# Writing out the gate layer's ScalarE, VectorE and TensorE programs without a loop

## What was changed

The three programs ask `pairs` for thirteen written-out rounds, which is all of them, and `rounds` then makes no loop. SyncE's and GpSimd's programs keep theirs. `Windows` (for VectorE here) and `Slots` now load their word once for eight and four pairs in written-out code too. Other layers' programs are not touched.

```diff
     for i in range(static):
         yield i
-    with eng.Fori(static, n) as i:
-        yield i
+    if static < n:
+        with eng.Fori(static, n) as i:
+            yield i
...
-    def __init__(self, k, eng, lag):
-        self.k, self.eng, self.lag = k, eng, lag
+    def __init__(self, k, eng, lag, unrolled=False):
+        self.k, self.eng, self.lag, self.unrolled = k, eng, lag, unrolled
 
     def __call__(self, u, j):
-        place = 0 if isinstance(u, int) else j % WORD
+        place = j % WORD
+        if isinstance(u, int):
+            place = (u - self.lag) % WORD if self.unrolled else 0
...
-    def __call__(self, u, j):
-        place = 0 if isinstance(u, int) else j % SLOTS
+    def __init__(self, k, eng):
+        self.k, self.eng = k, eng
+
+    def __call__(self, s):
+        place = s % SLOTS
         if place == 0:
-            self.word = self.eng.value_load(self.k.slot_row[0:1, bass.DynSlice(u - self.lag, 1)], ...
+            self.word = self.eng.value_load(self.k.slot_row[0:1, s:s + 1], ...
...
-                for u, i, j in pairs(act, slots=GRING):
+                for u, i, j in pairs(act, slots=GRING, static=NG // GRING):
...
-                there = Windows(k, dve, 3)
+                there = Windows(k, dve, 3, True)
...
-                for u, i, j in pairs(dve, slots=GRING):
+                for u, i, j in pairs(dve, slots=GRING, static=NG // GRING):
...
-                chosen = Slots(k, pe, 2)
+                chosen = Slots(k, pe)
...
-                for u, i, j in pairs(pe, slots=GRING):
+                for u, i, j in pairs(pe, slots=GRING, static=NG // GRING):
...
-                        segment(u - 2, (j - 2) % GRING, chosen(u, j))
+                        segment(u - 2, (j - 2) % GRING, chosen(u - 2))
...
-                    segment(s, s, chosen(s + 2, 0))
+                    segment(s, s, chosen(s))
```

More of the change, by code:

```diff
@@ L225 @@
 class Slots:
-    def __init__(self, k, eng, lag):
-        self.k, self.eng, self.lag = k, eng, lag
-    def __call__(self, u, j):
-        place = 0 if isinstance(u, int) else j % SLOTS
+    def __init__(self, k, eng):
+        self.k, self.eng = k, eng
+    def __call__(self, s):
+        place = s % SLOTS
         if place == 0:
-            self.word = self.eng.value_load(self.k.slot_row[0:1, bass.DynSlice(u - self.lag, 1)], min_val=0, max_val=2 ** (SLOT * SLOTS) - 1)
+            self.word = self.eng.value_load(self.k.slot_row[0:1, s:s + 1], min_val=0, max_val=2 ** (SLOT * SLOTS) - 1)
         return self.eng.snap((self.word >> (SLOT * place)) & (2 ** SLOT - 1)).with_bounds(min_val=0, max_val=GRING - 1)
```

## What the kernel has to compute

```python
ei = jnp.concatenate([x[src], edge_attr], axis=-1)        # 80000 x (256 + 64)
core = jnp.maximum(ei @ W1 + b1, 0.0) @ W2 + b2
gate = jax.nn.sigmoid(ei @ Wg + bg)
msg = gate * core
agg = jax.ops.segment_sum(msg, dst, num_segments=x.shape[0])
```

## Where the time went without the edit

| | |
|---|---|
| median of three runs | 4310.2 us |
| the profiled execution's own time | 4293.98 us |
| its span in the trace | 4292.2 us |
| TensorE matmul busy | 3696.5 us (86%) |
| VectorE busy | 2942.1 us (69%) |
| ScalarE busy | 1709.9 us (40%) |
| GpSimd busy | 2477.0 us (58%) |
| instruction queues q14, q8 | 207 and 46 packets, 1.70 and 0.75 MB |

### Its profile

One profiled execution on the slowest core, in us unless ns is written; L12 is line 12 of the kernel. 1 busy time (PEld: TensorE's weight loads), 2 busy tenths in 40 slices (PEclk: granted clock), 3 DMA queues, 4 the chain that ended last, 5 costly groups with the idle time before them and its releaser, 6 DMA issues. The chain is left out here.

```text
span 4292.2 us, 99058 instructions
## 1 busy us (share of the span) xinstructions
PE 3696.5 (86%) x19251; PEld 3121.0 (73%) x19252; DVE 2942.1 (69%) x9798; ACT 1709.9 (40%) x5137; POOL 2477.0 (58%) x2653
## 2 busy tenths in 40 slices
PE   8999999899999999776777777738999999999995
PEld 6777777677777777665556656525989888989884
DVE  5544444566666666877778777777877777777777
ACT  1111111221122121864555555564555555555552
POOL 7777777457777775007777777603444444444442
PEclk9999999999999999987999999978999999999996
DMA  8888877357777875013333333304655555555551
GB/s 252 260 249 246 244 235 234 99 164 232 233 235 235 236 232 174 1 24 99 106 106 106 106 107 106 88 1 141 172 164 164 163 156 163 163 164 164 164 163 51
DMA packets 435368, 687.09 MB, mean 160 GB/s; under 512 B 72912, under 2 KB 331179, under 8 KB 435115
## 3 DMA queue, kind: packets, MB, share of 16 engines
q0 software_dynamic: 142048, 415.74, 35.2%
q1 hardware_dynamic: 247995, 227.86, 17.2%
q10 hardware_dynamic: 45072, 41.05, 2.8%
HBM read 630.27 MB, written 54.08 MB: 159 GB/s over the span
## 5 line engine op out<-in xcount | busy, mean ns | idle before, releaser
L268 POOL DMA_INDIRECT l_rows<-p_table,l_idx x626 | 593.9, 949 | 665.0 <-ACT l_idx L255 562.1
L268 POOL DMA_INDIRECT l_rows<-x_table,l_idx x664 | 629.6, 948 | 261.7 <-issue 174.0
L275 DVE TENSOR_SCALAR l_hot<-iota,rel_t 128x128 f32<-128x128 f32 (+1 forms) x2664 | 676.9, 303 | 71.6 <-issue 65.1
L268 POOL DMA_INDIRECT l_rows<-h_table,l_idx x626 | 598.8, 957 | 203.1 <-issue 157.9
L268 POOL DMA_INDIRECT l_rows<-in_x,l_idx x626 | 593.3, 948 | 194.8 <-issue 189.9
L283 DVE TENSOR_TENSOR agg<-agg,l_seg 128x257 f32 (+1 forms) x1328 | 553.4, 417 | 194.8 <-issue 134.2
L1847 PE MATMUL l_p_core<-w,l_hidT 128*128 128x256 f32 x2504 | 593.6, 380 | 0.0
L1319 PE MATMUL l_seg<-l_rows,l_hot 128*128 128x257 f32 x1328 | 381.7, 413 | 207.8 <-DVE agg L283 181.4
L1847 PEld LDWEIGHTS l_p_core<-w,l_hidT 128*128 128x128 f32 x2504 | 477.2, 191 | 64.1
L536 PE MATMUL l_prod<-we,l_attr 128*128 128x256 f32 x1878 | 462.0, 383 | 4.6 <-issue 4.6
L836 PE MATMUL l_prod<-we,l_attr 128*128 128x256 f32 x1878 | 457.9, 380 | 0.0
(11 more groups left out here) (332 smaller groups left out, 7734.6 us busy)
## 6 DMA issues: line engine op xcount, KB each, us to landing
l_attr<-in_ea SPq DMA_DIRECT2D x626, 192.0 KB, 3.4
e_table<-l_made ACTq DMA_DIRECT2D x313, 128.0 KB
l_made<-e_table SPq DMA_DIRECT2D x313, 128.0 KB
l_attr<-in_ea SPq DMA_DIRECT2D x626, 64.0 KB
l_rows<-x_table,l_idx POOLq DMA_INDIRECT x664
l_rows<-in_x,l_idx POOLq DMA_INDIRECT x626, 4.1
l_rows<-h_table,l_idx POOLq DMA_INDIRECT x626
l_rows<-p_table,l_idx POOLq DMA_INDIRECT x626
```

What stands on the lines that cost most here:

```text
L268: nc.gpsimd.indirect_dma_start(rows[:, j, e, :], None, table, bass.IndirectOffsetOnAxis(idx[:, j, e:e + 1], 0)).then_inc(gathered[j], 16)
L275: last = nc.vector.tensor_scalar(hot[:, j, e, :], k.iota[:, :], col(k.rel_t, s * G + e), None, ALU.is_equal)
```

## Forecast, written ahead of the run

The prediction took TensorE to bound the kernel where the change acts. Removing loop edges (49 us) and slower pace (18 us) was to return 67 us, giving 4246 us, 8 times in 10 between 4230 and 4264 us.

## Timing with the edit

New time over old: 0.9838, so faster.

The changed kernel took 4240.11 us (median of four runs, 4237.37 to 4241.92) against 4309.7 us before: a ratio of 0.9838 with a 95% interval of 0.9821 to 0.9855, so it is faster by 1.6%. That lies inside the predicted 4230 to 4264 us. The profiled execution took 4238.49 us, its span is 4236.7 us.

The account below looks back on a forecast made before the run.

Parts of the forecast that it names:

- TensorE bounds the layer and has no gap in written-out code, 3.82 us a pair: Gate layer's written-out first round: TensorE is the bound, without gaps, five pairs at 3.82 us each.
- the second way of reckoning: Gate layer's sigmoids: 1253.9 us for 312 steps against 1191 us at 3.82 us each, so 63 us less.
- Eleven edges at 4.5 us, 49 us: At the loop's jumps back: TensorE's 32.2 us of waits plus 11 x 1.55 us for slow pairs, about 49 us.
- the slow pair after the wait: Behind a loop edge: a pair takes 5.37 us, 1.55 us over written-out pace, while TensorE works itself back up.
- late one-hots: At loop edges: VectorE's one-hots come late after its jump, and TensorE waits 32.2 us for them in all.
- The jumps of all three engines: Gate-layer loops: the change removes all three engines' jumps and computed waits; edges and pace together return 67 us.
- The slower pace between edges, 0.065 us a pair, 18 us: Between loop edges: pairs take 3.88 us, 0.065 us over written-out, from register work; 18 us over some 277 pairs.
- Slot words: counted as nothing: Written-out pairs: loading the slot word once for four pairs may improve the pace a little; nothing counted.
- The total, 67 us: Whole gain expected: 49 us from edges plus 18 us from the pace between them, both on TensorE's path.
- The rival: straight code must be fetched and stops the engines oftener: Written-out code: 24 fetch stops of 4.5 us cost 108 us, kernel about 4351 us; chance of slower 0.04.

## Looking back

### Why the prediction was right, and where a term was off

The main cause: with the loop, VectorE jumped back eleven times in the gate layer, each time after 24 pairs of code, and each time stood still for about 3.9 us (43.1 us in all) and for 1.4 us more (15.7 us in all) shortly after, waiting for nothing that the profile shows. TensorE, which sets the pace, ran out of work and stood idle for 35.2 of 1150 us. With VectorE's loop put back alone the gate layer's 313 sigmoids took 1250.8 us from first to last, with all three programs written out 1196.4 us, with all three looping 1253.9 us: 54.4 of the 57.5 us are reached with VectorE's loop alone.

- *TensorE bounds the layer and has no gap in written-out code, 3.82 us a pair.* Right: in 1090 us of the changed kernel TensorE's matmuls were busy for 1089.66 us at a granted clock of 1.00. Only the last three sigmoids come later, 16.2 us for three steps in both kernels. That is most of why the second way of reckoning, 312 steps of 3.82 us and 63 us saved, came out 5.5 us too high.
- *Eleven edges at 4.5 us, 49 us.* Right in place and in size. In the kernel before, the two pairs at an edge take 12.04 us together, 4.4 us over the pace, 48.4 us over eleven edges; with VectorE's loop alone it is 4.9 us an edge. The reason given for the slow pair after the wait, that TensorE works itself back up, holds only in part: the granted clock fell at seven edges (to about 0.6 over 4.5 us at the first) and stayed at 1.00 at four, where TensorE waited a second time, and both kinds cost about the same (4.3 and 4.5 us). VectorE's two stops set the price. The reading also blamed late one-hots, as the row of waits does. By the program the segment sum of pair u - 2 needs `l_low` of that pair, which VectorE makes right after its jump; its one-hots of that pair were made two pairs earlier. `l_hot` of the current pair is only what VectorE finished last before TensorE went on. The sum doesn't depend on it.
- *The jumps of all three engines.* VectorE's counted by far the most. TensorE's own jump makes the pair ahead of each edge 4.26 us long, 0.44 us over the pace and 4.9 us in all, a cost for which the prediction had no term. With VectorE written out and the other two looping, TensorE idled for 2.6 us in all at its own jumps and the layer took 9.8 us more than written out. Beside VectorE's loop, these 9.8 us shrink to 1253.9 - 1250.8 = 3.1 us, as TensorE, late by itself, waits less for VectorE: the two pairs at an edge cost 4.4 us and not 4.9.
- *The slower pace between edges, 0.065 us a pair, 18 us.* This is the term that was mis-sized. It was read off three pairs right behind an edge, which take longer than the others. Over the 21 pairs of each round that remain when the edge's two and the one ahead of it are left out, a pair of the kernel before takes 3.841 us on average, 0.021 us over the written-out 3.82: 4.9 us over 231 pairs in place of 18.
- *Slot words: counted as nothing.* They gave 3.6 us, not in the pairs but in the 20 or so steps behind them, where TensorE has little else to do. From the last sigmoid to the end it takes 76.1 to 76.9 us in the three traces in which TensorE loads the word for each step, and 69.6 to 73.1 us in the five in which it loads it once for four. These steps are straight code in all eight, but no run changes the words alone.
- *The total, 67 us.* Read pair by pair it is 48.4 + 4.9 + 4.9 + 3.6 = 61.8 us; the traces hold 57.5 + 3.6 = 61.1 us from first to last sigmoid and behind it, and a second comparison of before and after gave 62.6 us. The pace was counted 13 us too high, and TensorE's own jump and the words, which had no term, make up 8.5 us of that. That the 69.6 us of the first comparison come closer to 67 is luck: the kernel before scatters from 4292.88 to 4311.28 us, and its four runs there were all above 4308 us. Two executions of the kernel before that differ by 7.4 us, and two of the changed one that differ by 12.3 us, differ almost only ahead of the gate layer.
- *The rival: straight code must be fetched and stops the engines oftener.* It must be fetched, and it stops them less. Of the two instruction queues, q8 moved 1.11 MB in the layer in place of 0.08 MB. VectorE's stops put down to issue fell from 66 us (43.1 + 15.7 + 7.2) to 8.6 us, and TensorE's two rows of this kind are 0.7 and 0.3 us.

Whether VectorE's jump is dear is a matter of the length of the loop's body. With VectorE looping over 12 pairs of code in place of 24 it jumped 23 times, had no such stop, and the kernel took 4239.39 us, as fast as written out. In that run the instruction queue q14 moved 25 packets over the layer, with the 24-pair loop 89, with a 48-pair loop 66, and written out 54. In the trace of before it moved three from 3141.5 to 3149 us, around a stop, and two in the 83 us that follow. The Trainium skill, page "Runtime: NRT & Kernel Launch", section "Instruction fetch mechanics", says that a taken branch to code outside the two blocks that an engine holds forces a fetch before it can go on, and that TensorE holds four times as much as most engines. By that rule a jump within a body that fits needs no such fetch, and the 12-pair loop agrees, with 23 jumps and no stop; so may TensorE's loop of 24 pairs, which left 0.24 us idle at each jump while q8 moved 5 packets over the layer, against 68 written out. No run varies the length of TensorE's loop. That VectorE's 24-pair body is fetched anew is my reading of the packets and of that rule; the runs show by themselves that the step from 24 to 12 pairs takes the stop away.

### What to carry to other kernels

Look at each engine's loop edge in the timeline, not only at the bounding engine's: an engine that is 78% busy (895 of 1150 us) can stop the one that is full, through a buffer that it fills right after its jump. Before writing a program out, try a loop with a shorter body: here VectorE's loop over 12 pairs of code did as well as all 313 pairs written out, with ScalarE and TensorE written out in both. A lower clock beside a pause isn't yet its price: compare pauses with it and without it. Size the pace of a loop over a whole round, and not from the pairs next to its edge.

### What the runs showed of the hardware that I had not expected

A loop of half the length, with twice as many jumps, was faster by 51.8 us (4239.39 against 4291.17 us), as VectorE's jump went from 4.9 us to nothing that can be seen. TensorE's granted clock fell at seven of the eleven edges of the kernel before and stayed at 1.00 at four, and an edge cost 4.3 us with the drop and 4.5 us without it. With 48 pairs the stop was 2.9 us and single, with 24 it was 3.9 us and followed by a second of 1.3 us (13.8 us over eleven); why, no run here tells.
